# Matmuls whose result nobody reads, in TensorE's waits in the last third of a decoder layer

### Which function is being tuned?

```python
x = _layernorm(x + gated_delta_attention(x, ...))       # 16 key heads, 32 value heads of 128
x = _layernorm(x + cross_attention(x, ctx, mask))
x = _layernorm(x + ffn(x, w1, w2, w3))

# cross attention
scores  = einsum('bsd,bmd->bsm', x, ctx) / sqrt(D)
readout = einsum('bsm,bmd->bsd', softmax(where(mask, scores, -1e30)), ctx)

# feed forward; act_quant rounds to 8 bits by the row's maximum, weight_quant to -1, 0, 1
h = silu(act_quant(x) @ weight_quant(w1).T) * (act_quant(x) @ weight_quant(w3).T)
y = act_quant(h) @ weight_quant(w2).T
```

### What was edited?

Matmuls of one 128x128 tile of a bf16 weight with 512 columns of that weight are put on TensorE's queue at nine places; each writes a PSUM bank that a later instruction overwrites or that has been read, and nobody reads what they write. In the last step of the attention they also wait for the seventh copy of turned weights (`wt_copied`), behind which bank 2 is free; in the feed forward they wait for `hid_done`, the product of the gate and the up projection.

```diff
+def keep_turning(nc, m, tile, n):
+    for _ in range(n):
+        nc.tensor.matmul(tile[:], m.w1T[:, 0, 0:P], m.w1T[:, 0, 0:512], start=True, stop=True)
...
+            def idle_turns(n):
+                pe.wait_ge(wt_copied, 7)
+                keep_turning(nc, m, bank[2], n)
+
             def x32(b):
+                if b.it == STEPS - 1:
+                    idle_turns(4)
                 pe.wait_ge(t0_set, b.it + 1)
...
                 pe.wait_ge(u0_set, b.it + 1)
+                if b.it == STEPS - 1:
+                    idle_turns(2)
                 pe.wait_ge(xm_done, 3 * b.it + 2)
...
             def solve(b):
+                if b.it == STEPS - 1:
+                    idle_turns(3)
                 pe.wait_ge(u2_set, b.it + 1)
...
             def turn_out(b, c):
+                if c.it == STEPS - 1:
+                    idle_turns(2)
                 pe.wait_ge(xg_scaled, c.it + 1)
...
+    SPARE = (3, 7)
...
+            keep_turning(nc, m, bank[TURN_X[0]], 8)
             for b in range(NB):
                 pe.wait_ge(normed, b + 1)
...
+            keep_turning(nc, m, bank[READ[0]], 3)
             for b in range(NB):
                 pe.wait_ge(probs, b + 1)
...
+            keep_turning(nc, m, bank[SCORE[0]], 14)
             for b in range(NB):
                 pe.wait_ge(quant, b + 1)
...
             def down_proj(b):
+                pe.wait_ge(hid_done, 2 * b + 2)
+                keep_turning(nc, m, bank[SPARE[b]], (7, 1)[b])
                 pe.wait_ge(h_quant, HN * (b + 1))
...
                 last.then_inc(h_turned, 1)
+                keep_turning(nc, m, bank[SPARE[b]], 3)
                 pe.wait_ge(h_copied, b + 1)
```

### What did one profiled run look like?

One profiled execution on the slowest core, in us unless ns is written; L12 is line 12 of the kernel. 1 busy time (PEld: TensorE's weight loads), 2 busy tenths in 40 slices (PEclk: granted clock), 3 DMA queues, 4 the chain that ended last, 5 costly groups with the idle time before them and its releaser, 6 DMA issues. The chain is left out here.

```text
span 335.9 us, 8834 instructions; the slowest of 8 cores (317.2 to 335.9 us)
## 1 busy us (share of the span) xinstructions
PE 282.5 (84%) x3422; PEld 225.7 (67%) x3422; DVE 219.9 (65%) x572; ACT 168.2 (50%) x455; POOL 114.2 (34%) x301
## 2 busy tenths in 40 slices
PE   3965758569999999999999889989999997987363
PEld 1754536548877878887788678858887677875231
DVE  0287799448994998699178917991898242042664
ACT  1432639414871584388228713862477265232633
POOL 8022287074507432750545063507500730000000
PEclk9979997759999999999879989979999999598787
DMA  6239481391119125511921193129112111000000
GB/s 166 77 48 279 107 279 21 46 274 45 22 27 295 34 36 144 180 27 27 278 55 22 18 250 86 20 29 298 31 19 25 65 20 18 0 0 2 1 0 31
DMA packets 60074, 28.56 MB, mean 85 GB/s; under 512 B 40800, under 2 KB 55552, under 8 KB 60032
## 3 DMA queue, kind: packets, MB, share of 16 engines
q1 hardware_dynamic: 59440, 27.80, 32.0%
q10 hardware_dynamic: 592, 0.20, 0.3%
HBM read 25.72 MB, written 2.26 MB: 83 GB/s over the span
## 5 line engine op out<-in xcount | busy, mean ns | idle before, releaser
L975 DVE SCALAR_TENSOR_TENSOR conv<-bank,taps_w,conv 128x254 f32<-128x254 f32 (+2 forms) x192 | 77.1, 471 | 2.8 <-ACT conv L765 2.5
L462 PE MATMUL bank<-xT,w_in 128*128 128x256 f32 x256 | 71.5, 430 | 7.7 <-DMA w_in<-L_attn_W_qkvz 6.1
L417 POOL TENSOR_TENSOR prod<-blk,inv 64x15 f32<-64x15 f32 (+7 forms) x120 | 32.5, 271 | 99.8 <-DMA blk<-a_scratch 91.1
L462 PEld LDWEIGHTS bank<-xT,w_in 128*128 128x128 f32 x256 | 52.5, 215 | 17.3 <-DMA w_in<-L_attn_W_qkvz 6.5
L765 ACT ACTIVATE conv<-bank,taps_w 128x256 f32<-128x256 f32 x62 | 25.8, 468 | 52.6 <-PE bank L462 52.5
L419 POOL TENSOR_TENSOR inv<-inv,prod 64x15 f32<-64x15 f32 (+7 forms) x120 | 35.0, 292 | 9.4
L467 PE MATMUL bank<-w_in,xT 128*128 128x512 f32 x64 | 32.3, 629 | 4.0 <-DVE conv L975 4.0
L635 PE MATMUL bank<-wo,xgT 128*128 128x256 f32 x128 | 29.7, 385 | 0.3 <-ACT xgT L821 0.3
L1069 DVE TENSOR_SCALAR X<-bank 64x512 f32<-64x512 f32 x8 | 5.6, 695 | 33.5 <-PE bank L582 33.5
L392 POOL TENSOR_TENSOR diag<-ident,beta 128x1024 f32<-128x1024 f32 x8 | 15.2, 1896 | 35.6 <-DVE W L985 33.3
L778 ACT ACTIVATE mixed<-conv 128x512 f32<-128x512 f32 x32 | 20.0, 625 | 13.6 <-DVE conv L975 13.6
(11 more groups left out here) (191 smaller groups left out, 499.0 us busy)
## 6 DMA issues: line engine op xcount, KB each, us to landing
w_in<-L_attn_W_qkvz SPq DMA_DIRECT2D x16, 512.0 KB, 7.6
w_in<-L_attn_W_qkvz SPq DMA_DIRECT2D x16, 256.0 KB, 5.3
egb<-eg_scratch SPq DMA_DIRECT2D x16, 256.0 KB, 7.6
wo<-L_attn_W_out SPq DMA_DIRECT2D x8, 512.0 KB, 8.3
a_scratch<-AT SPq DMA_DIRECT2D x32, 32.0 KB, 1.7
U<-u_scratch SPq DMA_DIRECT2D x32, 32.0 KB, 2.0
w2s<-L_ffn_w SPq DMA_DIRECT2D x1, 704.0 KB, 10.3
w1s<-L_ffn_w SPq DMA_DIRECT2D x1, 640.0 KB, 7.3
```

The source lines that it names most:

```text
L417: pool.tensor_tensor(pr, col, row, ALU.mult).then_inc(inv_step, 1)
L462: last = nc.tensor.matmul(bank[j % 2][:, i * TOK:(i + 1) * TOK], w_in[f.par][:, k, tile_of(j, i), :], xT[:, k, :], start=(k == 0), stop=(k ...
L975: dve.scalar_tensor_tensor(out=z[:, seqs, s:T], in0=y[:, seqs, 0:T - s], scalar=taps_w[:, TAPS - 1 - s, ch:ch + 1], in1=z[:, seqs, s:T], o ...
```

### How fast was the old version?

| | before |
|---|---|
| median of 2 runs (lowest, highest) | 336.59 us (335.3, 337.89) |
| the profiled execution's own time | 337.66 us |
| its span (slowest core, 4) | 335.9 us |
| the next slowest core's span (2) | 329.5 us |
| mean granted TensorE clock of core 4 | 0.914 |
| TensorE busy, of the span | 282.5 us (84%) |
| TensorE busy from 304 to 310 / 310 to 316 / 316 to 322 us | 3.55 / 3.44 / 3.11 us of 6 |
| TensorE's wait ahead of the first turn of x (L1293) | 2.44 us |
| ahead of the turn of the probabilities (L1305) | 1.10 us |
| ahead of the turn of q (L1314) | 4.21 us |
| ahead of the turn of the hidden layer (L1332), first sequence | 2.08 us |
| ahead of the last product (L1337), both sequences | 1.01 us each |
| eight bf16 matmuls of 352 columns (L1323), first sequence | 2.44 us in the chain |
| the same eight for the second sequence, from 322.27 us | 0.76 + 0.76 us, overlapping |

### What was predicted before the run?

The prediction took a chain alternating between TensorE, often at half clock, and the engines it feeds as the bound. Gains of 3.2 us in the drain and 2.5 behind it, less 0.3 cost, made 5.4: 331.2 us, range 327.8 to 336.0.

### Faster or slower?

New time over old: 0.971, so faster.

| | before | after |
|---|---|---|
| median (runs) | 337.53 us (10) | 328.31 us (11) |
| lowest, highest | 333.47, 349.59 us | 324.97, 342.65 us |
| profiled execution: its time, slowest core's span | 337.66, 335.9 us | 329.31, 327.6 us |
| mean granted clock, lowest and highest core | 0.898, 0.917 | 0.946, 0.970 |

The ratio is 0.971 with a 95% interval of 0.965 to 0.977: 2.9% (2.35 to 3.46) or 9.8 us (7.9 to 11.7) less. By it the 336.59 us that were known ahead become 326.8 (324.9 to 328.7).

The account below looks back on a forecast made before the run.

Parts of the forecast that it names:

- the ceiling that it gave, 7.3 us: Drain plus cross attention and feed forward: the gain if the clock stays up throughout, 4.6 and 2.7 us, giving 329.3 us.
- What a full clock gives in the drain, 4.6 us: Attention's drain: 64-wide groups and transposes go from 1.97 us each to about 1.0, solve from 3.77 to 2.04.
- What it gives behind the drain, 2.7 us, of which 2.5 were taken: Cross attention: scores 1.87 to about 1.0 us, transposes 0.4 less; feed forward: 2.44 to 1.3, transposes of q 0.3 less.
- The drain's fillers hold the clock through only part of it, so 3.2 of 4.6: Attention's drain: a few fillers may hold the clock through only part, so 3.2 of 4.6 us were taken.
- Small tiles count for little: TensorE was busy at half clock from 284.9 to 290.6 us without the clock returning, so small tiles seem to count little.
- Fillers that outlast their wait cost 0.3 us: Filled waits on TensorE: fillers that outlast their wait, or wait for the weight copies, cost about 0.3 us.
- The other side, 339 us if the clock falls in spite of the fillers: Filled waits: at half clock each filler takes twice as long, 14 of them 6 us against a 4.2 us wait; about 339 us.

### Why the prediction had the mechanism right and the size too small

**The main cause.** Fillers, matmuls over the full array whose result nobody reads, keep TensorE's granted clock at 1.00 where it used to fall to 0.50, and the matmuls on the path then take little more than half the time. From the start of the seventh of the eight solves, some 70 us ahead of the end, the average core went from 69.3 to 61.1 us (62.5 in a second profile); the kernel took 0.971 (0.965 to 0.977) of its time. With fillers of 8 columns in the same places the clock fell again and the ratio was 0.997 (0.990 to 1.005), so the added instructions and waits have no visible part in it, at most 1 of the 2.9%. Fillers in the drain alone gave 0.989 (0.982 to 0.995), fillers behind it alone 0.984 (0.976 to 0.992). Behind the drain they held the clock on all 24 cores of three profiles; in the drain they held it on 23 cores of 32, and without them on none. The Trainium skill, TensorE: Matmul & The Clock Gate, What's actually happening, says that the array's clock is throttled by default and that activity releases it; this case's profiles agree, with 1.00 on all eight cores through the filled stretch behind the drain.

**Where the prediction erred.** It forecast 331.2 us, 5.4 less, with a range down to 327.8. The measured ratio puts 336.59 us at 326.8 (324.9 to 328.7), below that range. The direction was right, and the cause too; two terms of the sum were too small: what the drain gives was cut too far, and what the stretch behind it gives was read from the slowest core alone. Of the 4.4 us that are missing, the first accounts for 1.5 (4.7 measured in the first profile, 3.2 taken), the second for 1.1 (3.6 and 2.5) and the cost of the fillers for 0.3; the rest of about 1.5 lies in none of its terms. Even the ceiling that it gave, 7.3 us, lies below the average core's 8.2. Step by step:

- *What a full clock gives in the drain, 4.6 us.* Right in its size, in part by luck. The three groups of 1.97 us were forecast at about 1.0 each and came out at 1.14, 1.09 and 1.14; solve was forecast at 2.04 and took 2.05. That leaves 4.3 us on core 4, from which it was worked out (40.1 us up to the first turn of x before, 35.8 after). The average core had more to lose, 40.4, and gained 4.7.
- *What it gives behind the drain, 2.7 us, of which 2.5 were taken.* This term failed. It was summed from core 4 alone, the slowest of the profile, and what the slowest core showed there was the best case: its clock was back at 1.00 through the rest of the feed forward. The average core gained 3.6 us (28.9 to 25.3). TensorE's timeline of core 5 of the kernel before has what core 4's lacks:

```profile
309.04 1.38 PE L1323 MATMUL bank<-w3T,qT 128*128 128x352 bf16 x4
310.22 1.00 PE L1323 MATMUL bank<-w1T,qT 128*128 128x352 bf16 x4
...
315.90 1.57 PE L1337 MATMUL bank<-w2T,hT 128*128 128x256 bf16 x6 [1.01 <-ACT hT L1380]
319.96 1.57 PE L1337 MATMUL bank<-w2T,hT 128*128 128x256 bf16 x6 [1.01 <-ACT hT L1380]
```

  On core 4 it reads:

```profile
327.60 0.93 PE L1337 MATMUL bank<-w2T,hT 128*128 128x256 bf16 x6 [1.01 <-ACT hT L1380]
```

  The last product takes 1.57 us twice on core 5 and 0.93 on core 4, and after the change it takes 0.93 on all cores. Five of the eight cores had at least one slow last product before, and the way from the turn of x to the up projection took 11.5 to 12.5 us by core. Together these are why the stretch behind the drain varied from 27.4 to 30.6 us before; after the change it takes 25.3 on every core. On core 4 itself 2.7 was too much: its stretch behind the drain had only 27.4 - 25.3 = 2.1 us to lose. Of the 1.3 us forecast there for the transposes of x and the scores 0.9 came: from the first turn of x to the end of the scores took 3.20 us before, on core 4, and 2.28 after, on core 2. The second turn still starts 0.65 us behind the first, when VectorE has the second x ready, and the scores take about 1.2 us behind it where 1.0 was forecast.
- *The drain's fillers hold the clock through only part of it, so 3.2 of 4.6.* The doubt was right in kind: the drain gained 4.7 us in one profile, where no core fell, and 3.2 in another (40.4 to 37.2), where three of eight fell at the 64-wide products. But the clock wasn't held through part of the drain on every core: five of the eight kept it throughout (35.5 to 36.2 us), and the three others took 38.7 to 40.1. The profile beside the main ratio is the one in which the discount was too large by 1.5 us.
- *Small tiles count for little.* Shown: with fillers on a 32x32 corner of the array the clock was 0.50 over eight microseconds in which TensorE was busy throughout, the clock fell in the drain on all eight cores, and the kernel took 1.005 (0.997 to 1.012) of its time. They count for something, though: the last products ran at full clock on all eight cores, against three of eight before. The Trainium skill, TensorE: Matmul & The Clock Gate, Architectural detail: the array is 16× 32×32, not 1× 128×128, says that the array is built of 16 sub-arrays of 32x32; these fillers used a 32x32 corner.
- *Fillers that outlast their wait cost 0.3 us.* They cost next to nothing while the clock holds: the wait from the last output matmul to the first turn of x is 2.45 us before and 2.44 after, filled, and ahead of the turn of q 1.2 us stay empty. The copies of the weights were done in time; the 32-wide products start 0.90 us after the step ahead of them instead of 0.83. Where the clock fell in spite of them, solve came 0.5 us later behind the products ahead of it than before (1.18 us against 0.68).
- *The other side, 339 us if the clock falls in spite of the fillers.* It didn't happen to the change as a whole, but the corner fillers show it as described: on four cores fourteen of them took 6.15 us at half clock against the 6 that were forecast, and the kernel had no gain.

**What stays open.** The average core's 8.2 us in the first profile lie inside the measured 9.8 (7.9 to 11.7). A second set of runs of the same change gave 0.980 (0.970 to 0.991), some 6.6 us, beside 6.8 in its profile. In the runs from which that ratio is taken the span of the average core fell from 325.2 us (11 runs) to 317.8 (2 runs), 7.4 us. In the first set it was 317.8 after the change too (6 runs), against 325.5 in the profile of the kernel before, the only run of that set with a record of each core. So the average core gained 7 to 8 us in both, and what the first ratio has above that hangs on the slowest core of each run; whether it is noise isn't settled. How often a core's clock falls in runs without a profile wasn't measured either; their 317.8 us are nearer to the average core of the profile in which none fell (318.0) than to the one in which three did (320.0).

### What carries over to other kernels?

Where a chain passes back and forth between TensorE and other engines, read the granted clock by stretch on every core before pricing a change: behind the drain the cores lost their clock for stretches of different length, and the slowest core alone gave 2.7 us for a term that was 3.6 on the average. Fill TensorE's waits with matmuls over the full array that are sure to end inside the wait, and count each filler at half clock too, as 14 of them took 3.2 us where the clock held and 6.15 where it didn't. In a stretch of 32- and 64-wide tiles, with fillers only in its waits of 0.6 to 0.8 us, the gain came on 23 cores of 32; whether more fillers would hold the rest wasn't tried. A gain on TensorE also ends where the next wait begins: ask what else the following step waits for, as the second turn of x did for VectorE.

### What did the runs show of the hardware that was not expected?

- TensorE can be busy without a break and stay at half clock: 8 us at 0.50 in one stretch, of which 6.15 were matmuls on a 32x32 corner of the array. What a matmul does with the array matters beside how long it lasts.
- Short waits were enough for the clock to fall: in the drain of the kernel before, the longest waits of TensorE around the fall were 0.83 and 0.61 us, ahead of 32-wide products, and it fell on eight cores of eight.
- The same program with the same fillers kept its clock in the drain on 8 of 8 cores in one profile and on 5 of 8 in another.
- With the scores faster, ScalarE's table load of 1.28 us ahead of the exponential came onto the chain, level with the row maximum: 0.7 us of room before, none after. The Trainium skill, ScalarE: Activation LUTs, What ACT_TABLE_LOAD costs, gives about 1283 ns for the load, and the trace agrees.
